# First statistics and layer-0 addition moved into the attentions, and K restacked with one transfer per copy

## The edit

The block that computed statistics and roots of the input is gone. Both attentions now compute them within, in three groups (batch 0, batch 1, batches 2 to 7), the root as an exponential of a logarithm with one Newton step. The first attention loads x batch by batch, with its weights' transfers among them, and sets its constants itself; the memsets of V and k_stack wait for batch 0's normalisation. The second attention loads the results of the first mixture into the space of ctxT, adds them to x batch by batch, and asks for its weights in the same block, with the first product's weights on a semaphore of their own. In both, K's restacking issues one transfer of 64 KB for each copy of a part (6 for each half) in place of 3 with a repeated source.

```diff
+COPIES = (((0, 3, 0), (3, 2, 0), (5, 1, 0)),
+          ((0, 1, 0), (1, 1, 0), (2, 1, 0), (3, 1, 1), (4, 1, 1), (5, 1, 2)))
...
+class Norm:
+    def __init__(self, ctx, nc, name, C, MV, RSTD, groups):
+        self.C, self.MV, self.RSTD, self.groups = C, MV, RSTD, groups
+        self.stat = ctx.enter_context(nc.semaphore(f"{name}_norm_stat"))
+        self.root = ctx.enter_context(nc.semaphore(f"{name}_norm_root"))
+        self.step = ctx.enter_context(nc.semaphore(f"{name}_norm_step"))
+        self.n = 0
+    def tiles(self, g):
+        return slice(self.groups[g][0] * TT, self.groups[g][1] * TT)
+    def statistics(self, dve, X, b):
+        done = 2 * TT * b
+        for t in range(TT):
+            dve.bn_stats(self.C["stats"][:, t, :], X[:, b * TT + t, :]).then_inc(self.stat, 1)
+        dve.wait_ge(self.stat, done + TT)
+        for t in range(TT):
+            dve.bn_aggr(self.MV[:, b * TT + t, :], self.C["stats"][:, t, :]).then_inc(self.stat, 1)
+        dve.wait_ge(self.stat, done + 2 * TT)
+    def roots(self, act, g):
+        of = self.tiles(g)
+        act.wait_ge(self.stat, 2 * TT * self.groups[g][1])
+        act.activation(self.C["root"][:, of], self.MV[:, of, 1], ACT.Ln,
+                       bias=self.C["eps"][:, 0:1]).then_inc(self.root, 1)
+        act.wait_ge(self.root, 2 * g + 1)
+        act.activation(self.C["root"][:, of], self.C["root"][:, of], ACT.Exp, scale=-0.5).then_inc(self.root, 1)
+    def newton(self, dve, g):
+        of = self.tiles(g)
+        guess, half = self.C["root"][:, of], self.C["root2"][:, of]
+        dve.wait_ge(self.root, 2 * g + 2)
+        dve.scalar_tensor_tensor(half, guess, -0.5, guess, ALU.mult, ALU.mult).then_inc(self.step, 1)
+        dve.wait_ge(self.step, 3 * g + 1)
+        dve.scalar_tensor_tensor(half, self.MV[:, of, 1], EPS, half, ALU.add, ALU.mult).then_inc(self.step, 1)
+        dve.wait_ge(self.step, 3 * g + 2)
+        dve.scalar_tensor_tensor(self.RSTD[:, of], half, 1.5, guess, ALU.add, ALU.mult).then_inc(self.step, 1)
+        dve.wait_ge(self.step, 3 * g + 3)
...
+        norm = Norm(ctx, nc, "A0", C, MV, RSTD, ((0, 1), (1, 2), (2, B)))
+        x_done = [sem(f"x_in{b}") for b in range(B)]
...
+                def load(b):
+                    of = slice(b * TT, (b + 1) * TT)
+                    sp.dma_start(X[:, of, :], x_in[:, of, :]).then_inc(x_done[b], 16)
+
+                load(0)
                 sp.dma_start(WDKV[:], w["W_DKV"]).then_inc(weights, 16)
                 sp.dma_start(WUQ[:], w["W_UQ"]).then_inc(weights, 16)
                 sp.dma_start(WUK[:], w["W_UK"]).then_inc(weights, 16)
+                load(1)
                 sp.dma_start(WUV[:], w["W_UV"]).then_inc(weights, 16)
                 sp.dma_start(WO[:], w["W_O"]).then_inc(weights, 16)
+                for b in range(2, B):
+                    load(b)
 
                 def max_rows(b, g):
...
                     for a, dst in ((0, QA), (1, KA)):
                         src = scratch[b, a, half].rearrange("i (d r) t -> i d (r t)", d=DQ)
-                        for r0, n, i in ((0, 3, 0), (3, 2, 1), (5, 1, 2)):
+                        for r0, n, i in COPIES[a]:
                             row = 64 * half + DQ * r0
-                            part = src[0:n] if a == 0 else src[i:i + 1].broadcast_to([n, DQ, PAIRS * T])
                             sp.dma_start(dst[row:row + DQ * n, b % 2, :, :].rearrange("n r t -> n (r t)"),
-                                         part).then_inc(stacked, 16)
+                                         src[i:i + n]).then_inc(stacked, 16)
...
+                pool.memset(C["eps"][:], EPS).then_inc(ready, 1)
...
+                pool.memset(C["q_stack"][:].bitcast(F32), 0.0).then_inc(ready, 1)
+                pool.wait_ge(xn_done, TT)
                 pool.memset(V[:], 1.0).then_inc(cleared, 1)
+                pool.memset(C["k_stack"][:].bitcast(F32), TWO_ONES).then_inc(ready, 1)
+                pool.memset(C["zero"][:, :, :], 0.0).then_inc(C["zero_set"], 1)
...
+                def first_statistics(b):
+                    dve.wait_ge(x_done[b], 16)
+                    norm.statistics(dve, X, b)
+
                 m = 0
+                first_statistics(0)
+                norm.newton(dve, 0)
                 for time in TIMES:
                     if 0 <= time + 2 < B:
                         layernorm(time + 2)
                     for p in range(PAIRS):
+                        if (time, p) == (-2, 5):
+                            first_statistics(1)
+                            norm.newton(dve, 1)
+                        if time == -2 and p > 5:
+                            for b in range(2, 5) if p == 6 else range(5, B):
+                                first_statistics(b)
+                        if (time, p) == (-1, 4):
+                            norm.newton(dve, 2)
                         for v in range(UNITS):
                             pair = max_pair(time, p)
                             if pair is not None:
...
+                act.wait_ge(ready, 1)
+                norm.roots(act, 0)
...
+                            if time == -2 and (p, v) in ((5, 0), (7, 2)):
+                                norm.roots(act, 1 if p == 5 else 2)
...
+        FF = CT[:, :, :].rearrange("p b (t d) -> p b t d", t=TT)
...
-                sp.dma_start(WC[:], w["WcT"]).then_inc(weights, 16)
+                sp.dma_start(FF[:, 0], ffn_out[:, 0:TT, :]).then_inc(ffn_in[0], 16)
                 sp.dma_start(BQK[:], w["bqk"].rearrange("(a p) -> p a", p=P),
-                             allow_slow_non_contiguous=True).then_inc(weights, 16)
+                             allow_slow_non_contiguous=True).then_inc(first_weights, 16)
+                sp.dma_start(WC[:], w["WcT"]).then_inc(first_weights, 16)
+                sp.dma_start(BV[:, :, :], w["bc"][256:].rearrange("(a h n) -> a h n", a=1, h=2)
+                             .broadcast_to([P, 2, T])).then_inc(weights, 16)
                 sp.dma_start(BO[:], w["bo"].rearrange("(p a) -> p a", a=1),
                              allow_slow_non_contiguous=True).then_inc(weights, 16)
                 sp.dma_start(WO[:], w["WoT"].rearrange("(c p) n -> p c n", p=P)).then_inc(weights, 16)
-                sp.dma_start(BV[:, :, :], w["bc"][256:].rearrange("(a h n) -> a h n", a=1, h=2)
-                             .broadcast_to([P, 2, T])).then_inc(weights, 16)
...
 
-                def norm_coefficients():
-                    dve.scalar_tensor_tensor(SHIFT[:, :], MV[:, :, 0], -1.0, RSTD[:, :], ALU.mult, ALU.mult)\
+                def combine(b):
+                    xs = X[:, b * TT:(b + 1) * TT, :]
+                    dve.wait_ge(ffn_in[b], 16)
+                    dve.tensor_tensor(xs, xs, FF[:, b], ALU.add).then_inc(added, 1)
+                    dve.wait_ge(added, b + 1)
+                    norm.statistics(dve, X, b)
+
+                def norm_coefficients(g):
+                    of = norm.tiles(g)
+                    norm.newton(dve, g)
+                    dve.scalar_tensor_tensor(SHIFT[:, of], MV[:, of, 0], -1.0, RSTD[:, of], ALU.mult, ALU.mult)\
                         .then_inc(coef_done, 1)
-                    dve.tensor_scalar(GAIN[:, :], RSTD[:, :], 1.0, None, ALU.add).then_inc(coef_done, 1)
-                    dve.wait_ge(weights, LANDED)
-                    dve.tensor_scalar(BSM[:, :], BQK[:, :], 0.01, None, ALU.mult).then_inc(coef_done, 1)
+                    dve.tensor_scalar(GAIN[:, of], RSTD[:, of], 1.0, None, ALU.add).then_inc(coef_done, 1)
+
+                def small_bias():
+                    dve.wait_ge(first_weights, FIRST_LANDED)
+                    dve.tensor_scalar(BSM[:, :], BQK[:, :], 0.01, None, ALU.mult).then_inc(bias_done, 1)
 
                 def reduce(m, pair, v):
...
-                norm_coefficients()
                 m = 0
+                combine(0)
+                norm_coefficients(0)
+                small_bias()
                 for time in TIMES:
                     for p in range(PAIRS):
                         s = PAIRS * time + p
+                        if (time, p) == (-2, 7):
+                            combine(1)
+                            norm_coefficients(1)
+                            for b in range(2, 5):
+                                combine(b)
+                        if (time, p) == (-1, 1):
+                            for b in range(5, B):
+                                combine(b)
+                        if (time, p) == (-1, 4):
+                            norm_coefficients(2)
                         for v in range(TT):
                             pair = max_pair(time, p)
...
                     tile = b * TT + t
-                    if t == 0 and b >= 1:
-                        act.wait_ge(aux_full, aux_turn[("XT", b - 1)] + 1)
+                    if t == 0:
+                        act.wait_ge(coef_done, 2 * min(b, 2) + 2)
+                        if b >= 1:
```

(135 more changed lines are left out.)

17 lines of the change are left out of this document (8 added, 9 removed).

## The program it belongs to

```python
x = L0_attn_x                                        # (8, 512, 128)
x = x + _L0_attn_ref(_layernorm(x), ...)             # 16 heads of 8, causal, K and V from a latent of 32
x = x + _L0_ffn_ref(_layernorm(x), ...)              # top-1 of 8 experts, capacity 768, gelu
x = x + _L1_attn_ref(_layernorm(x), ...)             # 16 heads, q and k of 8, v of 64, leaky_relu; h + proj(h)
x = x + _L1_ffn_ref(_layernorm(x), ...)              # top-2 of 8 experts, relu
def _layernorm(x, axis=-1, eps=1e-05):
    m = jnp.mean(x, axis=axis, keepdims=True)
    v = jnp.var(x, axis=axis, keepdims=True)
    return (x - m) / jnp.sqrt(v + eps)
```

## Where the time went without the edit

| what | before |
|---|---|
| time, median of 3 (lowest to highest) | 1769.89 us (1768.84 to 1775.55) |
| profiled execution: its time, its span | 1773.37 us, 1771.5 us |
| PE, DVE, ACT, POOL busy | 74%, 51%, 44%, 46% |
| DMA, mean over the span | 79 GB/s |
| first attention, batch 0: first transposition of XN, first maxima from the stacks | 24.31 us, 63.68 us |
| second attention, batch 0: first transposition of XN, first restack issue, first maxima | 695.63 us, 716.38 us, 736.04 us |

### Profiler output for the unedited kernel

One profiled execution on the slowest core, in us unless ns is written; L12 is line 12 of the kernel. 1 busy time (PEld: TensorE's weight loads), 2 busy tenths in 40 slices (PEclk: granted clock), 3 DMA queues, 4 the chain that ended last, 5 costly groups with the idle time before them and its releaser, 6 DMA issues. The chain is left out here.

```text
span 1771.5 us, 24539 instructions
## 1 busy us (share of the span) xinstructions
PE 1312.0 (74%) x8202; PEld 595.4 (34%) x8202; DVE 911.5 (51%) x1552; ACT 775.8 (44%) x1499; POOL 807.8 (46%) x861
## 2 busy tenths in 40 slices
PE   3588888888706861299999989999999950059981
PEld 1233333333505850022222222222222240048881
DVE  4466666665321324277677767777776133012223
ACT  1266666667202322056566556566655510024330
POOL 3133333333044430047576757576766604744441
PEclk9998999999657985589999999999999965579996
DMA  2332232230043742221212222122211104137765
GB/s 69 78 90 78 83 92 87 60 78 22 1 112 101 200 114 73 53 56 46 71 44 62 58 48 60 46 62 56 71 35 27 38 13 109 50 88 203 195 195 154
DMA packets 143449, 140.83 MB, mean 79 GB/s; under 512 B 22992, under 2 KB 117648, under 8 KB 140272
## 3 DMA queue, kind: packets, MB, share of 16 engines
q1 hardware_dynamic: 123568, 118.52, 25.6%
q0 software_dynamic: 7104, 14.66, 2.4%
q10 hardware_dynamic: 12672, 6.29, 1.3%
HBM read 98.17 MB, written 40.47 MB: 78 GB/s over the span
## 5 line engine op out<-in xcount | busy, mean ns | idle before, releaser
L775 POOL TENSOR_TENSOR A_prob_sums<-A_probs 128x1024 f32<-128x1024 f32 x128 | 302.4, 2362 | 195.7 <-ACT A_probs L915 174.2
L820 DVE TENSOR_REDUCE A_neg_max<-A_work 128x2 f32<-128x1024 f32 x256 | 312.1, 1222 | 144.5 <-PE A_work L1010 143.3
L915 ACT ACTIVATE A_probs<-A_scores 128x512 f32<-128x512 f32 x512 | 277.7, 596 | 189.9 <-PE A_scores L999 186.1
L1024 PE MATMUL A_o<-A_probs,A_v 128*64 128x512 f32 x1024 | 276.6, 619 | 2.4 <-ACT A_ctxT L922 2.4
L1532 ACT ACTIVATE F_hT<-F_hp,F_w 128x256 f32<-128x256 f32 x252 | 105.4, 471 | 300.2 <-PE F_hp L1500 299.0
L332 ACT ACTIVATE A_probs<-A_scores 128x512 f32<-128x512 f32 (+1 forms) x384 | 179.6, 521 | 91.3 <-PE A_scores L403 91.2
L1592 POOL DMA_INDIRECT results<-F_ys,F_xs x126 | 121.3, 962 | 163.5 <-DVE F_ys L1555 142.9
L1489 PE MATMUL F_tp<-identf,F_xs 128*128 128x128 f32 x126 | 26.6, 294 | 175.4 <-DMA F_xs<-x_slots 175.1
L257 DVE TENSOR_REDUCE A_neg_max<-A_work 128x8 f32<-128x1024 f32 x64 | 78.4, 1226 | 114.4 <-PE A_work L421 114.4
L1010 PE MATMUL A_work<-k_stack,q_stack 48*128 48x512 bf16 x512 | 106.0, 394 | 39.0 <-DMA k_stack<-qk_scratch 32.8
L1510 PEld LDWEIGHTS F_yp<-F_w,F_hT 128*128 128x128 f32 x1008 | 122.1, 192 | 3.2
(11 more groups left out here) (207 smaller groups left out, 1998.2 us busy)
## 6 DMA issues: line engine op xcount, KB each, us to landing
A_recip<-A_recips SPq DMA_DIRECT2D x64, 256.0 KB, 4.0
F_w<-in_L_ffn_w SPq DMA_DIRECT2D x63, 258.0 KB, 3.2
F_w<-in_L_ffn_w SPq DMA_DIRECT2D x63, 256.0 KB, 3.4
qk_scratch<-A_qk_parts SPq DMA_DIRECT2D x64, 192.0 KB, 3.2
x_slots<-zero SPq DMA_DIRECT2D x16, 520.0 KB, 3.6
F_xs<-x_slots SPq DMA_DIRECT2D x63, 130.0 KB, 3.4
q_stack<-qk_scratch SPq DMA_DIRECT2D x32, 192.0 KB
k_stack<-qk_scratch SPq DMA_DIRECT2D x32, 192.0 KB
```

The costliest lines, as they stand in the source:

```text
L775: pool.tensor_tensor(PS[:, s % 3, c], PT[:, n % RING], PT[:, n % RING + 1], ALU.add)\
L820: dve.tensor_reduce(M[:, g % 2, v, 2 * i:2 * i + 2], WORK[:, m % 2], AX.X, ALU.max, negate=True).then_inc(w_free, 1)
L915: act.activation(PT[:, n % RING, half, :], S[:, half, :], ACT.Exp, scale=scale).then_inc(exp_done, 1)
L1024: i = pe.matmul(O[DV * half:DV * half + DV, :], V[:, kt, at:at + DV], PT[:, n % RING, half, :], start=(kt == 0), stop=(kt == TT - 1))
```

## Measured

Change in run time: -4.2%.

The changed kernel took 1697.82 us (median of 4 runs, 1696.26 to 1703.22), the kernel before 1772.72 us beside it (1768.84 to 1777.42). The ratio is 0.9582, with a 95% interval of 0.9546 to 0.9617: about 75 us less, where 47 were forecast. The profiled execution took 1696.60 us, with a span of 1694.8 us.

The account below looks back on a forecast made before the run. One chain was taken to bound both ramps: TensorE waits for batch 0's normalisation, then its stacks. Gains 16 + 23 + 8 + 3 = 50, less about 3, gave 1770 - 47 = 1723 us, range 1706 to 1738.

Parts of the forecast that it names:

- later stacks are hidden: Both attentions after their first stacks: restacking of later batches is not waited for, so the bulk keeps its time.
- The earlier starts, 16 and 23 us: Batch 0's normalisation ends near 8 us in the first attention, near 669.6 in the second, removing about 16 and 23 us.
- ScalarE's seven loads: Second attention: ScalarE issues seven loads first, so batch 0's roots come near 668 us, though statistics end near 666.
- The 3 us that the forecast took off for displaced work and contention: Whole kernel: about 3 us of the summed gain of 50 lost to displaced work and contention of loads.
- The first stacks, 8 and 3 us: First restacking: 8 us saved in the second attention; 3 us in the first, where batch 1's normalisation becomes the limit.
- the division of 1.5 MB by 135 GB/s: Second attention's first restack: separate transfers spread, so 1.5 MB takes 11.6 us in place of 19.7.
- The bulk, 0 us: Most of both attentions is limited by other engines and keeps its work, so only the two ramps are summed.
- The way to slower: Three more K transfers per half, 0.62 us issue each, delay row maxima by 59 us: 1790 us; slower 0.03.

## Looking back

### Why the prediction was right in direction and too small

The forecast was 1723 us, 47 us less than before; the kernel took 1697.8, 75 less. Of the 76.7 us between the two profiled executions, 38.9 are the earlier starts of the two attentions, which the forecast had. The step that failed is "later stacks are hidden": it put the running batches of both attentions, the bulk from first maxima to last scores, at no gain, and they became 34.5 us shorter.

The main cause of the gain that was missed is K's restacking in the running batches of the first attention. The stacks themselves are hidden, but not what is issued behind them. With the repeated source TensorE waited 14.2 us there for row maxima, transfers of 6 KB that the score products need. In six of the eight batches these products began only 8.7 to 9.4 us after the issue, as the row maxima ran in line with restack packets, and at four of the seven waits the clock fell to half, in one of them for 6 us. With all of the change but K's copies the kernel took 1730.6 us, with K's copies as well 1697.8: 33 us, or 25 by the ratios to the kernel before that was timed beside each (0.9725 and 0.9582). With K's copies alone, added to the kernel before, the time fell from 1778.3 to 1747.5 us, and the first attention from its first maxima to its last scores took 368.7 us in place of 387.0, with no such wait. In the whole change it took 366.2.

*The earlier starts, 16 and 23 us.* Right. The traces show 16.7 us to the first attention's first transposition and 22.2 us from the result's load to the second attention's first restack. ScalarE's seven loads did hold its root, as forecast: it came at 629.36, 2 us later than the statistics allowed. The 3 us that the forecast took off for displaced work and contention do not show: the stretches that the change does not touch grew by 0.7 and 0.6 us.

*The first stacks, 8 and 3 us.* The mechanism was right in half and the size wrong. The step that was mis-sized is the division of 1.5 MB by 135 GB/s, as if separate transfers would use all engines. The 135 GB/s were the rate of a busy moment before; after the change the share was 0.75 for 4 us, at 131 GB/s, and then 0.53 for 10 us, at 89 GB/s. The second attention's first maxima began 17.8 us after the first issue, in place of 19.7: 1.9 us, not 8. In the first attention the way from transposition to maxima became 2.8 us shorter, as forecast, with batch 1's preparation and the stack level at the end (the maxima waited 1.20 us for the stack).

On the shares, the Trainium skill, "DMA: Bandwidth & Descriptors", section "Why a DMA increments its semaphore by 16 and not by 1", says that a transfer runs on the largest number of engines, up to 16, that divides the slowest dimension of both its patterns, and that a transfer issued as these are takes the lowest-numbered ones. An estimate by that rule: a source repeated three or two times would take 3 and 2 engines of 16, one copy of 8 rows 8 of 16, row maxima of 3 rows 3. The traces agree on the first two, with shares of 0.18 and of 0.12 to 0.14 (3 and 2 engines of 16 are 0.19 and 0.13), and lie near the third, with 0.53 over 10 us (8 of 16 are 0.50). For the row maxima no share shows it; but with K's copies taken back the last four of their six packets ran between restack packets with gaps of 0.003 us at most, as they would on the same engines.

*The bulk, 0 us.* Wrong, and the largest part: 20.8 us in the first attention and 13.7 in the second. In the first it is shown from both sides, by adding the copies alone and by taking them away alone. Two parts make up the 20.8 us: TensorE was busy 8.9 us less (325.3 in place of 334.2), at a mean granted clock of 0.97 in place of 0.94, and idle 11.9 us less, with 13.1 us less wait for row maxima (0.4 in place of 13.5) and about 1 us more of other waits. With all of the change but K's copies both came back, at 334.3 us, 0.94 and 14.2 us of waits. That the waits bring the clock down is seen at four of seven of them, and was not tried by itself. In the second attention the copies were worth 13.9 us by timed medians (1711.7 with the repeated source there, 1697.8 without), but its bulk differed by 7 us and more between profiles with the same transfers in it, so only the 2 us at its first stack are shown in the trace; the cause of the rest is open.

*The way to slower.* It had K's greater number of transfers cost 0.62 us of issue each. They cost 0.35, so six took 2.11 us where three had taken 1.97. The row maxima issued behind half a restack came sooner, not later: their last packet started 3.2 to 5.1 us after the issue, against 7.4 to 8.2 with the repeated source.

What stays open is by what the row maxima are held. Issuing one group ahead of the restack moved the wait to the next group and gained nothing (ratio 1.0002, 0.9964 to 1.0039), so it goes with the order of issue. Sending the row maxima through ScalarE's queue lowered the waits to 6.6 us with the repeated source, but left 10.2 us with the copies split, and in both their packets still came up to 7.3 us after the issue. So neither a held SyncE queue nor the few engines of the repeated source accounts by itself for both runs. That pair put 64 issues into ScalarE's stream and the second half of the restack beside the row maxima, so it is no clean test.

### What to carry to other kernels

A transfer whose landing is itself hidden can still set the pace: look for small transfers that are issued next behind it and that an engine waits for in every iteration. The waits for row maxima, 7 times 1.3 to 4.0 us, stood in the profile before, and windows around them show a DMA share mostly below 0.2 and, at three of the seven, the clock at half; the sum should have priced both. When a repeated source is taken apart, read from the share how many engines each piece will use before dividing bytes by the best rate in the trace.

### What the runs showed of the hardware

- Eight or so of the 16 DMA engines carried not much more than two or three: at a share of 0.53 the changed kernel's first restack in the second attention moved 89 GB/s over 10 us, while the tail of the repeated-source transfers moved 57 GB/s at 0.16 over 12 us. What limits the eight was not tried.
- Row maxima of 6 KB, whose packets mostly take 0.08 us each, had their last packet start 2.0 to 2.5 us after the issue with no restack just ahead, and 7.4 to 8.2 us right behind half a restack with the repeated source.
- Behind a wait of 1.44 us in a busy stretch, with TensorE busy 0.66 of 2 us just ahead, TensorE ran for 6 us at a granted clock of 0.50, with work to do. At three of the seven such waits of that run the clock did not fall.
- Four normalisations on VectorE took 5.83 us beside a memset of V on GpSimd, and 1.12 us ahead of it.
